# Fillers in TensorE's waits, and causal buffers moved out of the expert weights' place

### What does this kernel compute?

```python
h = tok(x)                                   # embedding and norm
h = h + L0_attn(layernorm(h))
h = h + L0_ffn(layernorm(h))                 # attention and 8 gated matrices
h = h + L1_attn(layernorm(h))                # causal, rotary, 16 heads
h = h + L1_ffn(layernorm(h))
# L1_ffn: the token's expert e = argmax(router @ x); I = 704
#   y = down_w[e] @ (silu(gate_w[e] @ x) * (up_w[e] @ x))
```

### What was edited?

The weights and buffers of the causal attention move out of `W`: some to a new SBUF tensor, `EX1` and `vaug` to `v_all`, `rot_a`, `rot_b`, `ots` and one of `en` to `late`. Only `w_o1`, `o_sb`, `oT` and one `eT` stay, in the place of expert 7's down weights. Gate and up weights of all 8 experts and the down weights of 7 are now loaded after layer 0; the down weights of expert 7 after the last logits. TensorE gets `idle(n)`: n matmuls 128x512 in bf16 into bank 7 whose results nobody reads. TensorE's wait for the expert weights moves behind 16 of these.

```diff
-    w_qk1 = carve(5, (KD, 2 * D))
-    w_v1 = carve(5, (KD, D))
-    w_o1 = carve(5, (KD, D))
+    w_o1 = carve(7, (KD, D))
+    o_sb = carve(7, (D,))
+    oT = carve(7, (KD, P))
+    eT = [carve(7, (KD, P)), carve(5, (KD, P))]
+
+    causal = sb("causal", [P, KD * 3 * D + 2 * HD + 5 * D])
...
+    w_qk1 = keep((KD, 2 * D))
+    w_v1 = keep((KD, D))
+    cosb = keep((HD,))
+    sinb = keep((HD,))
+    xn = [keep((D,)) for _ in range(2)]
+    xT = [keep((KD, P)) for _ in range(2)]
+    en = [keep((D,)), late[:, 6 * D:7 * D]]
+    rot_a = late[:, 0:2 * D].rearrange("p (h d) -> p h d", d=HD)
+    rot_b = late[:, 2 * D:4 * D].rearrange("p (h d) -> p h d", d=HD)
+    ots = late[:, 4 * D:4 * D + 4 * P]
+    EX1 = v_all[:, 0:H * P].rearrange("p (f j n) -> p f j n", f=2, j=4)
+    vaug = [v_all[:, H * P + 2 * D * u:H * P + 2 * D * (u + 1)].rearrange("p (h c) -> p h c", h=H) for u in range(4)]
...
-        def load_expert(e):
+        def load_gate_up(e):
             gu = W[:, e, 0:GU].rearrange("p (k g i) -> p k g i", k=KD, g=2)
             load(gu[:, :, 0, :], rows(dr["gateT"][e], KD), "experts_in")
             load(gu[:, :, 1, :], rows(dr["upT"][e], KD), "experts_in")
+
+        def load_down(e):
             wd = W[:, e, GU:WE].rearrange("p (k d) -> p k d", k=KI)
...
         sp.wait_ge(s["c_acc"], B)
-        for e in range(5):
-            load_expert(e)
+        for e in range(E):
+            load_gate_up(e)
+        for e in range(E - 1):
+            load_down(e)
...
         sp.wait_ge(s["e_lgs"], B)
         sp.wait_ge(s["h_upd"], B)
-        sp.wait_ge(s["e_xout0"], 8 * B)
-        sp.wait_ge(s["e_xout1"], 8 * B)
-        for e in range(5, 8):
-            load_expert(e)
+        load_down(E - 1)
...
+        def idle(n):
+
+            for _ in range(n):
+                masked(b7, mask_qk)
...
+            if i == B + 2:
+                idle(9)
             if u is not None:
                 pe.wait_ge(s["h_sel"], 2 * u + 2)
...
                 scores(qT[r % 2], kT[r % 2], HD, False, "h_S1")
+            if i in (B, B + 1):
+                idle(4)
+            if i == B + 2:
+                idle(5)
             if u is not None:
                 pe.wait_ge(s["h_OTs"], u + 1)
...
                 heads_T(b7, pad[r % 2][:, 0], "h_QM")
+            if i == B + 2:
+                idle(4)
             if u is not None:
                 pe.wait_ge(s["h_o"], u + 1)
...
                 transpose(b5, o_sb, KD, "h_oT")
+            if i == B + 3:
+                idle(13)
             if w is not None:
                 pe.wait_ge(s["e_xn"], w + 1)
...
             step_d(i)
 
 
+        idle(8)
         pe.wait_ge(s["e_lgs"], B)
         pe.wait_ge(s["r_dve"], 6)
...
         ins.then_inc(s["r_pe"], 1)
 
+        idle(32)
         pe.wait_ge(s["r_hots"], 3)
...
+        pe.wait_ge(s["r_tables"], 1)
+        idle(16)
         pe.wait_ge(s["experts_in"], 16 * 4 * E)
-        pe.wait_ge(s["r_tables"], 1)
         skewed(pe, step_f, NJ, 5)
...
             def exponentials(f):
                 if f == 0:
                     act.wait_ge(s["h_S2"], r + 1)
-                    if not due(r):
-                        act.wait_ge(s["c_acc"], B)
                     if due(r):
                         act.wait_ge(s["h_PV"], r)
```

More of the change, by code:

```diff
@@ L128, in program @@
     t01 = v_all[:, 0:2 * D].rearrange("p (a d) -> p a d", a=2)
-    first = {0: 0, 2: 0, 5: 0}
+    first = {0: 0, 2: 0, 5: 0, 7: GU}
     def carve(e0, shape, parts=P):
@@ L136, in carve, with split @@
         first[e0] = at + n
-        count = 3 if e0 else 2
+        count = {0: 2, 2: 3, 5: 2, 7: 1}[e0]
         assert first[e0] <= count * WE, first
-        flat = W[:, e0:e0 + count, :].rearrange("p e w -> p (e w)")[0:parts, at:at + n]
+        return split(W[:, e0:e0 + count, :].rearrange("p e w -> p (e w)")[0:parts, at:at + n], shape)
+    def split(flat, shape):
         if len(shape) == 2:
@@ L173, in program, with keep @@
     b_g = carve(2, (E,))
-    w_qk1 = carve(5, (KD, 2 * D))
-    w_v1 = carve(5, (KD, D))
-    w_o1 = carve(5, (KD, D))
+    w_o1 = carve(7, (KD, D))
[3 more added lines that the diff above has]
+    causal = sb("causal", [P, KD * 3 * D + 2 * HD + 5 * D])
+    kept = [0]
+    def keep(shape, flat=causal):
+        n = int(np.prod(shape))
+        lo, kept[0] = kept[0], kept[0] + n
+        return split(flat[:, lo:lo + n], shape)
+    w_qk1 = keep((KD, 2 * D))
[10 more added lines that the diff above has]
+    vaug = [v_all[:, H * P + 2 * D * u:H * P + 2 * D * (u + 1)].rearrange("p (h c) -> p h c", h=H) for u in range(4)]
     pos_t = carve(5, (D,))
@@ L184, in program @@
     b_o = carve(2, (D,))
-    cosb = carve(5, (HD,))
-    sinb = carve(5, (HD,))
     typ = carve(5, (B,))
@@ L189, in program @@
     n0 = carve(5, (D,))
[L190 to L201, removed]
     uT = [carve(5, (KD, P)) for _ in range(2)]
@@ L212, in program @@
     glog = carve(5, (E,))
-    es = PT.rearrange("p h t -> p (h t)").rearrange("p (e d) -> p e d", e=E)
+    es = carve(5, (E, D))
     es_sum = es[:, 4:6, :]
-    en = [carve(5, (D,)) for _ in range(2)]
-    eT = [carve(5, (KD, P)) for _ in range(2)]
     free = [0]
@@ L312, in program @@
     o_heads = over_heads(o_sb)
-    EX1 = PT.rearrange("p h t -> p (h t)").rearrange("p (f j n) -> p f j n", f=2, j=4)
     EX = EX0.rearrange("p (f j n) -> p f j n", f=2, j=4)
```

### What does the profiler show before the change?

One profiled execution on the slowest core, in us unless ns is written; L12 is line 12 of the kernel. 1 busy time (PEld: TensorE's weight loads), 2 busy tenths in 40 slices (PEclk: granted clock), 3 DMA queues, 4 the chain that ended last, 5 costly groups with the idle time before them and its releaser, 6 DMA issues.

```text
span 790.3 us, 16400 instructions
## 1 busy us (share of the span) xinstructions
PE 692.1 (88%) x5850; PEld 482.6 (61%) x5851; DVE 418.3 (53%) x910; ACT 268.2 (34%) x573; POOL 349.2 (44%) x593
## 2 busy tenths in 40 slices
PE   2777999999999999977899999987249999999992
PEld 1655666666666556533677777775127777777772
DVE  4766587878886665525577777643602222222220
ACT  1324444444444333421556555552001111111110
POOL 5863555666544443233444444431032444444431
PEclk9878999999999999989999999975569999999997
DMA  7500000000000000004940000000741111111110
GB/s 207 172 15 8 9 8 10 9 1 2 2 2 1 2 2 2 2 1 138 315 125 29 28 29 29 28 15 27 242 128 34 41 42 51 41 46 53 31 40 8
DMA packets 28052, 39.07 MB, mean 49 GB/s; under 512 B 5645, under 2 KB 21134, under 8 KB 27984
## 3 DMA queue, kind: packets, MB, share of 16 engines
q1 hardware_dynamic: 23904, 27.92, 11.7%
q0 software_dynamic: 4080, 10.23, 4.5%
HBM read 31.72 MB, written 7.21 MB: 49 GB/s over the span
## 4 chain that ended last, share of the span: by engine, by line
PE 69%; DVE 10%; ACT 6%; POOL 6%; issue 4%; DMA 3%; SPq 2%; DVEq 0%; POOLq 0%; ACTq 0%
PE PS L605 23%; PE PS L904 14%; PE PS L919 8%; PE PS L780 5%; PE PS L599 4%; POOL W L528 4%; DVE W L1312 4%; PE PS L801 2%; PE PS L731 2%; PE PS L660 2%; DMA W<-in_downT 2%; ACT W L1095 2%; PE PS L935 2%; DVE W L1203 2%; ACT W L956 2%
## 5 line engine op out<-in xcount | busy, mean ns | idle before, releaser
L605 PE MATMUL PS<-W 128*128 128x256 f32 (+3 forms) x968 | 295.5, 448 | 28.4 <-DMA W<-in_L_attn_wvT 12.0
L605 PEld LDWEIGHTS PS<-W 128*128 128x128 f32 x968 | 162.0, 206 | 104.4 <-issue 53.8
L956 ACT ACTIVATE W<-PS 128x256 f32<-128x256 f32 (+3 forms) x226 | 84.6, 398 | 176.1 <-PE PS L599 73.0
L904 PE MATMUL PS<-W,late 128*128 x368 | 118.1, 465 | 1.8 <-DVE late L1527 1.8
L904 PEld LDWEIGHTS PS<-W,late 128*128 128x128 f32 x368 | 68.9, 193 | 33.7 <-issue 3.7
L599 PE MATMUL PS<-ident,W 128*128 128x128 f32 x288 | 51.9, 298 | 12.1 <-DVE W L1183 9.4
L435 POOL TENSOR_TENSOR rs<-rs,neghalf 128x1 f32<-128x1 f32 x96 | 57.2, 596 | 8.0
L558 POOL DMA_INDIRECT out<-v_all,si x23 | 23.2, 1010 | 81.4 <-DVE v_all L1504 81.4
L599 PEld LDWEIGHTS PS<-ident,W 128*128 128x128 f32 x288 | 36.2, 151 | 33.3 <-issue 17.6
L522 POOL TENSOR_TENSOR pad<-W 128x256 f32<-128x256 f32 x32 | 22.6, 726 | 72.5 <-DVE W L1390 72.5
L1519 DVE TENSOR_TENSOR v_all<-PS,v_all 128x704 f32<-128x704 f32 x23 | 20.5, 892 | 59.1 <-PE PS L904 59.1
(11 more groups left out here) (164 smaller groups left out, 1079.2 us busy)
## 6 DMA issues: line engine op xcount, KB each, us to landing
W<-in_gateT SPq DMA_DIRECT2D x8, 704.0 KB, 11.8
W<-in_upT SPq DMA_DIRECT2D x8, 704.0 KB, 10.9
W<-in_downT SPq DMA_DIRECT2D x8, 448.0 KB, 13.2
W<-in_L_ffn_We SPq DMA_DIRECT2D x8, 256.0 KB, 6.4
W<-in_downT SPq DMA_DIRECT2D x8, 256.0 KB, 11.3
xn_rows<-W SPq DMA_DIRECT2D x16, 128.0 KB, 1.7
h_rows<-h SPq DMA_DIRECT2D x16, 128.0 KB, 1.8
W<-W SPq DMA_DIRECT2D x64, 2.0 KB
```

What stands on the lines that cost most here:

```text
L605: ins = pe.matmul(dst, a, b, start=n == 0, stop=n == len(lhsT) - 1)
L904: ins = pe.matmul(PS[:, 1 + 2 * half + n, 0:IH], xsT[u][:, k, :], w, start=k == 0, stop=k == KD - 1)
L956: act.activation(dst, src, ACT.Copy, **k).then_inc(s[sem], 1)
```

### How long did it take before?

| what | value |
|---|---|
| median of 3 runs | 785.98 us |
| the profiled execution, its own time | 792.01 us |
| its span in the trace | 790.3 us |
| TensorE busy | 692.1 us, 88% |
| granted clock, 500 to 510 us | 1.00 of full speed |
| granted clock, 520 to 530, 540 to 550, 560 to 570 us | 0.61, 0.50, 0.50 |
| granted clock, 580 to 590, 590 to 600 us | 0.64, 1.00 |
| TensorE busy, 560 to 570 and 570 to 580 us | 1.55 and 0.99 of 10 us |
| DMA, 380 to 400 us; 560 to 570 us | 309 GB/s; 360 GB/s |
| four bf16 matmuls 128x512 with the mask (L618), at 370 us | 1.02 us |

### Did it help?

Run time went down by 0.83%.

| | before | after |
|---|---|---|
| median of 20 runs each | 787.46 us | 783.09 us |
| lowest and highest | 783.92 to 793.87 us | 778.84 to 787.77 us |
| the profiled execution, its own time | 792.01 us | 782.48 us |
| its span | 790.3 us | 780.8 us |

The ratio of after to before is 0.9917, with a 95% interval from 0.9895 to 0.9939: a gain of 6.5 us (0.83% of 787.46), somewhere between 4.8 and 8.3 us. The 20 runs before include the three that the prediction knew; their median came out 1.5 us higher.

A forecast was written before the change was run, and what follows sets the result against it. Bounds: TensorE at half rate from 522.73 us, then its 11.60 us wait for the last expert's down weights. Gains of 16 to 17 us, less 5 to 6 us stall and about 1 us lowered clock, net 10: 776 us, range 767 to 783.

The forecast's parts named there:

- The half clock costs about 8 us up to the last router logits: Attention's drain on TensorE: fillers keeping the clock save about 3.2 us in one step and about 5 us more after it.
- Fillers give back about 1 us: TensorE's tail: fillers of about 0.25 us each, longer than the wait they sit in, give back about 1 us.
- The router's tables go from 14 to 13 us: After the last logits: the router's tables need 14 us and should keep 13.
- The gathered tokens land about 2 us after the gather is issued: Start of the expert part: the gather, no longer among 6.5 MB of expert loads, lands about 2 us after issue.
- The first expert transposes come some 15 us earlier, and the warm start saves 2 more: Start of the expert part: first matmul's transposes some 15 us earlier, warm clock 2 more, 16 to 17 us together.
- The early load stands before the first store, so the third tile's normalisation stalls 5 to 6 us, with 1 us of lowered clock behind it: Attention's third tile: VectorE waits 5 to 6 us for a store behind the 16.6 MB load; about 1 us lowered clock.
- Net 10 us: Whole kernel: the 16 to 17 us gain, less the VectorE stall and lowered clock, leaves 10 us.
- The way to the other side, fillers that do not hold the clock: Tail: 32 fillers last some 14 us instead of 7, the queue's stall is added, 790 us; slower had chance 0.07.

### Why was the prediction right in its direction and too large?

The kernel became 6.5 us faster (ratio 0.9917, interval 0.9895 to 0.9939) because matmuls without a use (fillers) keep TensorE's clock at its full rate through the attention's last four steps, the drain, and bring it back before the first expert matmuls; the earlier start of the expert part, which the moved buffers and early loads allow, is paid back by a stall that the same loads cause. The fillers alone, on the kernel before, measured a ratio of 0.9901; the moved buffers and loads alone 1.0017. With a third buffer of normalised rows, which removes the stall, the whole change measured 0.9857 with fillers and 0.9949 without.

- *The half clock costs about 8 us up to the last router logits.* Right. From the last full step's scores to the last logits the traces show 38.67 us before (519.14 to 557.81) and 30.52 after (525.72 to 556.24). In the kernel before the granted clock was 0.50 at 540 to 550 us, after it 1.00; without fillers the stretch took 38.7 to 38.9 us, whether the loads were moved or not. Not all of it ran at half rate, as the prediction has it: the scores at 532.82 and the transposes behind them were back at 1.18 and 0.66 us, their times at the full rate, before the next wait of 1.83 us. The Trainium skill says in "TensorE: Matmul & The Clock Gate", in the part on the HAM clock gate, that the gate shows two states, half and full rate, chosen by how busy TensorE has lately been; the traces agree, with 0.50 and 1.00 in the stretches without and with fillers.
- *Fillers give back about 1 us.* The 8.15 us above are already net of it. One overrun is seen: behind the 16 fillers before the experts, the first of which ran at a clock of 0.50 and which took 4.92 us together, the transposes start 5.05 us after the tables; with the third buffer and no fillers they start 4.24 us after them.
- *The router's tables go from 14 to 13 us.* Mis-sized: 14.14 us before, 13.66 after; nearly all of it is VectorE's chain of small operations, which the clock does not touch.
- *The gathered tokens land about 2 us after the gather is issued.* Mis-sized: with the third buffer and no fillers the transposes that wait for them start 2.97 us after it (573.91 to 576.88), in the kernel after, behind the fillers, 3.78 us (571.17 to 574.95).
- *The first expert transposes come some 15 us earlier, and the warm start saves 2 more.* Counted from the scores where the drain begins, they come 14.2 us earlier (63.46 us before, 49.23 after): 8.15 us up to the last logits, 0.48 in the tables and 5.60 behind them, where the prediction's terms make about 7, 1 and 7. That the sum came so near is partly luck, as the misses offset each other in part. The way from the transposes to the second tile's matmul falls from 9.27 to 7.38 us, 1.9 us. Together 16.1 us, against 16 to 17 predicted.
- *The early load stands before the first store, so the third tile's normalisation stalls 5 to 6 us, with 1 us of lowered clock behind it.* The mechanism and the stall were right: VectorE waited 5.62 us. The clock behind it was mis-sized, and this is the step that failed: the granted clock was 0.52 and 0.50 from 419 to 429 us, and the step grew by 8.6 us (19.06 against 10.47). The transposes behind the wait came 5.2 us later in the step than in the one before it, and the rest of the step took 3.4 us longer, instead of 1. With a third buffer and the same loads the step was 10.47 us again. The Trainium skill says in "DMA: Bandwidth & Descriptors", under queues, rings and completion order, that each DMA engine takes a queue's descriptors in order; the trace agrees: the store was issued at 408.79 us behind the loads and landed 9.66 us later.
- *Net 10 us.* By the stages of the two traces it is 16.1 less 8.6, 7.5 us; by the runs 6.5 us (4.8 to 8.3). The profiled spans differ by more, 9.5 us, because the execution traced before was already 2.0 us behind at the router logits near 410 us, ahead of the stall; 1.5 us of that arose in one step from 381 to 388 us, with a granted clock of 0.91 at 380 to 400 us against 1.00 after. The predicted 776 us stood 1.3% under the 785.98 us known then; the median of 783.09 us stands at the upper end of the range of 767 to 783 us and 0.6% under the 787.46 us measured beside it, and the ratio says 0.83%.
- *The way to the other side, fillers that do not hold the clock:* did not happen in the drain; the 32 fillers took 7.07 us, not 14, and the clock was 1.00 up to 560 us and 0.97 at 560 to 570. In part it did behind them: the clock was 0.50 at 570 to 572 us.

What stays open: how much the stall costs in executions that were not traced. The trace gives 8.6 us; comparing the ratios with two and three buffers gives 4.7 us with fillers (0.9917 and 0.9857) and 5.4 us without (1.0017 and 0.9949), each with intervals some 4 us wide to either side. Single executions also differ where the change does nothing: the scores of the third attention step started at 393.54 us in the execution traced before and at 388.51 in that of the fillers alone, though both run the same instructions up to there. So the stages are compared by their own lengths, and the runs by their ratios.

### What carries over to other kernels?

Where an engine with a clock gate waits in short pieces in a serial tail, filling the waits with idle work can be worth more than removing the wait that looks largest: here the fillers alone brought as much as the whole change, and the early loads without their stall about 4 us. Before a load is pulled forward, list what stands behind it on the same queue, and which buffer waits for that; one more buffer of 256 columns turned 0.9917 into 0.9857. A stall of a few microseconds also costs the time until the clock is back, here 3.4 us on top of 5.2.

### What did the runs show of the hardware?

- The low clock came back after waits of quite different kinds: one of 5.09 us after full activity, without fillers, waits of 0.97 and 1.83 us in succession, and, with fillers around them, waits of 1.51 and 1.26 us. After the one of 5.09 us it was back at 0.95 in the window from 429 us, after TensorE had been busy since 421.24.
- The granted clock is not the same in every execution of the same instructions. From the transposes at 344 us to the matmuls of 8 columns behind them it was 7.47 us in the execution traced before (344.88 to 352.35) and 4.52 us in that of the fillers alone (344.33 to 348.85), with 0.83 and 1.00 granted at 340 to 360 us.
- The gate and up weights (rows of 2816 bytes) came faster than the down weights (rows of 1024 bytes); that the length of the rows is the cause is not shown, as no run changes it alone. In slices of 2.5 us the DMA moved 391 to 411 GB/s while gate and up weights were loaded, and 231 to 253 GB/s in most of the slices of the down weights, as this row of the DMA view of the kernel after shows (340 to 440 us in 40 slices):

```profile
GB/s 0 0 0 7 0 0 0 0 0 0 88 411 407 404 395 402 393 402 397 398 404 391 343 233 253 236 247 247 245 231 280 89 85 7 0 0 0 105 10 0
```

- Bf16 fillers of 128x512 take 0.22 us each at the full clock (7.07 us for 32) and 0.31 us on average where the clock rose from 0.50 to 1.00 under them (4.92 us for 16).
